# The late routing one tile later, its scatters four by four, expert rows by token, and the last sums shared by two engines

## The chip, the cores and the metric

The kernel runs on one core of a Trainium2 chip. The metric is the time of one execution on the device in microseconds (us), as the median of several runs. One execution was also recorded by the hardware profiler; the profile, the trace and all rows below are of that one.

## The reference, cut to what matters

Two layers follow each other, each a cross attention and a mixture of experts, over 16 batches of 128 tokens with 128 features. The change touches only the experts of layer 1:

```python
logits = xt @ Wr.T                        # 2048 tokens, 8 experts
scores = softmax(logits); k_scores, k_ids = top_k(scores, 2)
k_w = k_scores / (k_scores.sum(-1) + eps)
h = relu(xt @ Wg[e].T) * (xt @ Wu[e].T)   # 512 wide
out = sum over the two chosen e of k_w * (h @ Wd[e].T)
x = x + out
```

Here `xt` is x after a LayerNorm. Each token needs just two of the eight experts.

## The kernel before, in words

`x` stays in SBUF as [token t, batch n, feature]. Layer 1's experts compute only the chosen pairs of token and expert. The work on them has four stages.

**Routing.** `Route` takes the batches in four groups, (0,4), (4,8), (8,11) and (11,16). The first three are routed inside layer 1's attention; the last, five batches, is routed inside the loop over tiles of `experts_layer1`. For a group, DVE finds the two best experts (`vector_best`, `vector_hits`), counts them (`vector_counts`), PE ranks every pair by two matmuls against a triangle and ones (`tensor_rank`, L1556 and L1557) and DVE turns ranks into rows of a DRAM tensor `routed` (`vector_places`, which counts `pos_done`). GpSimd (POOL in the profile) then scatters the normalised rows, with their weight and their destination, by an indirect DMA for each batch and pick (`gpsimd_scatter`, L1434): ten for the last group. In parallel `vector_spread`, `tensor_count`, `vector_valid`, `tensor_spots`, `vector_hot`, `tensor_table` and `vector_table` work out which 128 rows of `routed` and which expert each tile takes. The first 15 tiles (`EARLY`) are full already after three groups; the table of the rest comes with the last group.

**Tiles.** There are 39 (`TILES`). SP loads the 128 rows of tile i (`load_tile`, L1968) into one of eight buffers (`RING`). Tile i may be loaded only once the result of tile i-8 is out, and tile 15 and those behind it only once all scatters have landed:

```python
if i == EARLY:
    sp.wait_ge(route.table_done, 4)
    sp.wait_ge(route.scattered, 16 * PICKS * NB)
if i >= RING:
    sp.wait_ge(y_out[i % RING], 16 * (i // RING))
```

PE turns the rows of tile i+1 (`turn_rows`, L2085), multiplies tile i by the two first weights (`up`, L2093 and L2100) and tile i-1 by the last (`down`, L2109). ACT copies the gate's weights and the turned rows and rectifies (L2157); DVE multiplies the two halves (`multiply`, L2197), copies the other weights two tiles ahead (`copy_up`, L2205) and weighs the result (`copy_down`, L2212), which counts `y_done`. POOL scatters that result to the DRAM tensor `mixed` (L2067).

**The steps of the late routing** are written into that loop by hand: `route_step(i, late)` of PE, ACT and DVE runs once ahead of `down(i-1)` or `copy_down(i-1)` (late 0) and once behind it (late 1). The ranks are taken at (4, 1) on PE. POOL puts two scatters of rankings ahead of each result's scatter from i = 6 on.

**The end.** When all results are out, SP and ACT each issue four loads of `mixed` (`load_picked`, L2022), one for each part of four batches, the last part first. DVE adds parts 0, 1 and 2 to `x` (L2250, L2252), POOL part 3 (L2074, L2076), and SP and ACT store them. `mixed` holds the row of token t of batch n and pick i at row 2048 i + 128 n + t.

Of the kernel before, what the change touches and what calls it, by code (L numbers as in the profile page):

```python
# [23 lines left out]
NB = 16  # L24
# [1303 lines left out]
class Route:  # L1328
# [62 lines left out]
    def gpsimd_constants(self, g, part):  # L1391
        iota = dict(allow_small_or_imprecise_dtypes=True)
        if part == 0:
            self.build(g, g.memset(self.before, 1.0))
            self.build(g, g.affine_select(out=self.before, in_=self.before, compare_op=ALU.is_gt, fill=0.0, base=0,
                                          pattern=[[1, P]], channel_multiplier=-1))
        if part == 1:
            self.build(g, g.memset(self.one, 1.0))
            self.build(g, g.memset(self.so_far[:, 0, :], 0.0))
            self.build(g, g.iota(self.expert_no, [[1, E]], base=0, channel_multiplier=0, **iota))  # L1400
        if part == 2:
            self.build(g, g.iota(self.first_row, [[TOK, E]], base=0, channel_multiplier=0, **iota))
            self.build(g, g.iota(self.tile_no, [[1, TILES]], base=0, channel_multiplier=0, **iota))
            self.build(g, g.iota(self.spot, [[0, 1]], base=0, channel_multiplier=1, **iota))
        if part == 3:
            self.build(g, g.iota(self.steps16, [[NB, E - 1]], base=NB, channel_multiplier=0, **iota))
            for i in range(PICKS):
                ins = g.iota(self.pay[:, i, :, D].bitcast(I32), [[T, NB]], base=i * TOK, channel_multiplier=1)
            ins.then_inc(self.ready, 1)

    def gpsimd_rstd(self, g, k):
# [569 lines left out]
def experts_layer1(nc, io, keep, out):  # L1981


    with ExitStack() as ctx:
# [33 lines left out]
                eng.wait_ge(y_out[b], 16 * ((TILES - 1 - b) // RING + 1))  # L2018

        def load_picked(eng, k, i):  # L2020
            at = i * TOK + k * GT
            eng.dma_start(picked[:, k, i, :, :], mixed[at:at + GT].rearrange("(n t) d -> t n d", t=T)  # L2022
                          ).then_inc(picked_in[k], 16)

        def store(eng, k):
            some = slice(GB * k, GB * k + GB)
# [8 lines left out]
        with nc.Block() as block:  # L2035
            @block.sync
            def _(sp):
                for i in range(AHEAD, TILES):
# [5 lines that stand above are left out]
                    load_tile(sp, keep, i)  # L2044
                every_row_out(sp)
                for k in (NG - 1, 0, 1, 2):
                    load_picked(sp, k, 0)
                sp.wait_ge(x_done, 1)
                store(sp, 0)
                sp.wait_ge(x_done, 2)  # L2050
                store(sp, 1)
                sp.wait_ge(x_done, 3)
                store(sp, 2)
                sp.wait_ge(stored, 16 * NG)

            @block.gpsimd
            def _(g):
                route.gpsimd_rstd(g, last)
                route.gpsimd_twice(g, last)
                for i in range(TILES):  # L2060
                    b = i % RING
                    if 6 <= i < 6 + route.scatters(last) // 2:
                        route.gpsimd_scatter(g, last, 2 * (i - 6))
                        route.gpsimd_scatter(g, last, 2 * (i - 6) + 1)
                    g.wait_ge(y_done, i + 1)
                    g.wait_ge(rows_in[b], 16 * (i // RING + 1))
                    g.indirect_dma_start(  # L2067
                        out=mixed, out_offset=bass.IndirectOffsetOnAxis(ap=rows[:, b, D:D + 1].bitcast(U32), axis=0),
                        in_=y[:, b, :], in_offset=None,
                        bounds_check=PICKS * TOK - 1, oob_is_err=False).then_inc(y_out[b], 16)  # L2070
                k = NG - 1
                some = x[:, GB * k:GB * k + GB, :]
                g.wait_ge(picked_in[k], 32)
                g.tensor_tensor(some, some, picked[:, k, 0, :, :], ALU.add).then_inc(last_half_added, 1)  # L2074
                g.wait_ge(last_half_added, 1)
                g.tensor_tensor(some, some, picked[:, k, 1, :, :], ALU.add).then_inc(last_x_done, 1)  # L2076

            @block.tensor
            def _(t):
# [33 lines left out]
                def route_step(i, late):  # L2113
                    if (i, late) == (1, 0):
                        route.tensor_turn(t, route_ps, last, 0, GB)
                    if (i, late) == (1, 1):
                        t.wait_ge(route.xnT_done, last + 1)
                        route.tensor_turn(t, route_ps, last, GB, 2 * GB)
                    if (i, late) == (2, 0):
                        route.tensor_logits(t, route_ps, last)  # L2120
                    if (i, late) == (4, 1):
                        t.wait_ge(route.away_done, last + 1)
                        route.tensor_rank(t, route_ps, last)
                        route.tensor_count(t, route_ps, 1)
                    if (i, late) == (6, 0):
                        route.tensor_spots(t, route_ps, 1)
                    if (i, late) == (7, 0):
                        route.tensor_table(t, route_ps, 1)
# [16 lines left out]
            @block.scalar  # L2145
            def _(a):
                def copy_rows(i):
                    a.wait_ge(rows_turned, i + 1)
                    if i >= 2:
                        a.wait_ge(upped, i - 1)  # L2150
                    a.activation(rowsT[:, i % 2, :], turn_ps[:, 0:T], ACT.Copy).then_inc(rowsT_done, 1)

                def rectify(i):
                    a.wait_ge(gated, i + 1)
                    if i >= 2:
                        a.wait_ge(innered, i - 1)
                    a.activation(relu[:, i % 2, :], g_ps[:, i % 2, :], ACT.Relu).then_inc(relued, 1)  # L2157

                def copy_gate(i):
                    wait_table(a, i)  # L2160
                    at = a.value_load(route.column_entry(i), min_val=0, max_val=(E - 1) * WIDE)
                    if i >= 2:
                        a.wait_ge(gated, i - 1)
                    a.activation(wg[:, i % 2, :], wts[:, bass.ds(at, FF)], ACT.Copy).then_inc(wg_done, 1)

                def route_step(i, late):
                    if (i, late) == (1, 0):
                        route.scalar_turned(a, route_ps, last, 0, GB)
                    if (i, late) == (1, 1):
                        route.scalar_turned(a, route_ps, last, GB, 2 * GB)  # L2170
                    if (i, late) == (3, 0):
                        route.scalar_exp(a, last)

                a.wait_ge(keep["wts_in"], 16 * 3 * E)
                copy_gate(0)
                copy_rows(0)
                for i in range(TILES):
                    if i + 1 < TILES:
                        copy_gate(i + 1)
                        copy_rows(i + 1)  # L2180
                    rectify(i)
                    route_step(i, 0)
                    route_step(i, 1)
                every_row_out(a)
                for k in (NG - 1, 0, 1, 2):
                    load_picked(a, k, 1)
                a.wait_ge(last_x_done, 1)
                store(a, NG - 1)

            @block.vector  # L2190
            def _(v):
# [22 lines left out]
                def route_step(i, late):  # L2214
                    if (i, late) == (2, 1):
                        route.vector_below(v, last, route_ps)
                    if (i, late) == (3, 1):
                        route.vector_best(v, last)
                        route.vector_hits(v, last)
                    if (i, late) == (4, 0):  # L2220
                        route.vector_counts(v, last)
                        route.vector_spread(v, last, 1)
                    if (i, late) == (4, 1):
                        route.vector_shares(v, last)
                    if (i, late) == (5, 0):
                        route.vector_places(v, last, route_ps)
                        route.vector_valid(v, route_ps, 1)
                    if (i, late) == (6, 1):
# [9 lines left out]
                for i in range(TILES + 1):  # L2238
# [5 lines left out]
                    if i:  # L2244
                        copy_down(i - 1)
                    route_step(i, 1)
                for k in range(NG - 1):
                    some = x[:, GB * k:GB * k + GB, :]
                    v.wait_ge(picked_in[k], 32)
                    v.tensor_tensor(some, some, picked[:, k, 0, :, :], ALU.add).then_inc(half_added, 1)  # L2250
                    v.wait_ge(half_added, k + 1)
                    v.tensor_tensor(some, some, picked[:, k, 1, :, :], ALU.add).then_inc(x_done, 1)  # L2252


# [105 lines left out]
```

## Time and profile before

| | us |
|---|---|
| median of 3 runs | 764.06 (762.22 to 766.56) |
| the profiled execution's own time | 767.89 |
| its span, first to last instruction | 766.2 |
| PE busy | 642.2 (84%) |
| DVE busy | 544.7 (71%) |
| ACT busy | 483.4 (63%) |
| POOL busy | 333.1 (43%) |

Times in rows are us from the span's start. The loop over tiles begins at about 619 us. The page's shares are over the whole span; what a change inside the loop is worth is read from the rows of its own stretch, from what each engine was waiting for last.

### The profile page before, as it was taken

Reading aid. Unit: us, or ns where it says so; the run is one execution under the profiler, and the core shown is the slowest. Engines: PE = TensorE matmul, PEld = TensorE weight load, DVE = VectorE, ACT = ScalarE, POOL = GpSimd, SP = SyncE. Lnnn points to the kernel's source line nnn. Section 1 sums busy time; section 2 is a strip of 40 time slices with the busy share of each in tenths; the row PEclk is TensorE's granted clock in tenths of the full one; section 3 lists DMA queues with packets and bytes.
Section 4 is the critical chain, followed back from the end, with each engine's and each line's share of the span. In section 5 each row is a group of like instructions: output and inputs, shape, how many; then the busy total and the mean of one; then the engine's idle time right before and its main releaser. Section 6 shows DMA issues by size and latency. Waiting matters only on the chain. (4 is left out here: it accounts for less than half of the span.)

```text
span 766.2 us, 16753 instructions
## 1 busy us (share of the span) xinstructions
PE 642.2 (84%) x5471; PEld 534.1 (70%) x5471; DVE 544.7 (71%) x1155; ACT 483.4 (63%) x1180; POOL 333.1 (43%) x330
## 2 busy tenths in 40 slices
PE   4468788679999999998789799988898878989990
PEld 2346566458788787886667577777677678889990
DVE  8777899876878899887454677787878745434542
ACT  2555676558787888883554688867767843435540
POOL 4456887870322133300150344557466722733332
PEclk9856999759999999999999799999989999989995
DMA  4697656120899999202000031112110011211106
GB/s 131 138 239 159 116 116 127 19 61 15 231 172 179 163 149 160 56 1 64 32 0 1 6 92 52 50 55 69 51 61 25 19 36 29 61 53 45 47 25 164
DMA packets 121601, 62.58 MB, mean 82 GB/s; under 512 B 66082, under 2 KB 109989, under 8 KB 121392
## 3 DMA queue, kind: packets, MB, share of 16 engines
q1 hardware_dynamic: 95856, 45.71, 25.9%
q10 hardware_dynamic: 23392, 11.60, 10.1%
q0 software_dynamic: 2272, 4.24, 1.7%
q8 instruction: 44, 0.72, 0.4%
q14 instruction: 37, 0.30, 0.2%
HBM read 41.11 MB, written 19.83 MB: 80 GB/s over the span
## 5 line engine op out<-in xcount | busy, mean ns | idle before, releaser
L1028 DVE TENSOR_TENSOR b_in_lo<-b_inner,b_in_hi 128x512 fp32r<-128x512 f32 x128 | 101.4, 832 | 32.0 <-ACT b_in_hi L954 31.7
L966 ACT ACTIVATE b_inner<-b_up,b_b_now 128x512 f32<-128x512 f32 x128 | 87.4, 687 | 29.4 <-PE b_up L677 27.8
L1691 POOL TENSOR_TENSOR f_prob<-f_expd,f_rtotal 128x512 f32<-128x512 f32 x64 | 66.7, 1043 | 77.3 <-DVE f_rtotal L1902 73.5
L1834 ACT ACTIVATE f_expd<-f_s,f_negmax 128x128 f32<-128x128 f32 x256 | 90.9, 379 | 11.3 <-DVE f_negmax L1894 11.3
L557 POOL TENSOR_TENSOR a_prob<-a_expd,a_rtotal 128x1024 f32<-128x1024 f32 x32 | 76.0, 2375 | 33.5 <-DVE a_rtotal L489 21.0
L954 ACT ACTIVATE b_in_hi<-b_inner 128x512 fp32r<-128x512 f32 x128 | 79.8, 632 | 0.0
L2067 POOL DMA_INDIRECT expert_rows<-d_y,qk x39 | 38.5, 988 | 72.7 <-DVE d_y L2212 67.3
L668 POOL TENSOR_TENSOR b_w_hi<-b_w,b_zeros 128x512 fp32r<-128x512 f32 x14 | 22.6, 1615 | 106.1 <-DMA b_w<-in_W_dram 69.3
L2197 DVE TENSOR_TENSOR d_innerT<-d_relu,d_u 128x512 f32<-128x512 f32 x39 | 26.8, 687 | 57.8 <-ACT d_relu L2157 38.4
L1742 PE MATMUL f_t<-ident,f_prob 128*128 128x128 f32 x256 | 42.4, 290 | 22.8 <-POOL f_prob L1691 21.9
L1834 ACT ACTIVATION_READ_ACCUMULATOR f_expd<-f_s,f_negmax 128x1 f32 x256 | 56.0, 219 | 0.0
L1742 PEld LDWEIGHTS f_t<-ident,f_prob 128*128 128x128 f32 x256 | 29.6, 146 | 35.5 <-POOL f_prob L1691 30.8
L675 PE MATMUL b_up<-b_x_hi,b_w_hi 128*128 128x512 f32 x128 | 52.1, 407 | 2.6 <-PEq L370 2.6
L522 ACT ACTIVATE a_expd<-a_s 128x1024 f32<-128x1024 f32 x32 | 32.7, 1023 | 32.0 <-PE a_s L429 31.9
L675 PE MATMUL b_down<-b_in_hi,b_w_hi 128*128 128x512 f32 x128 | 50.9, 398 | 1.3 <-DVE b_in_lo L1028 1.3
L1842 ACT ACTIVATE f_probT<-f_t 128x512 f32<-128x512 f32 x64 | 38.6, 603 | 20.8 <-PE f_t L1742 20.7
L676 PE MATMUL b_up<-b_x_lo,b_w_hi 128*128 128x512 f32 x128 | 51.2, 400 | 0.0
L677 PE MATMUL b_up<-b_x_hi,b_w_lo 128*128 128x512 f32 x128 | 51.2, 400 | 0.0
L677 PE MATMUL b_down<-b_in_hi,b_w_lo 128*128 128x512 f32 x128 | 50.6, 395 | 0.0
L676 PE MATMUL b_down<-b_in_lo,b_w_hi 128*128 128x512 f32 x128 | 50.4, 394 | 0.0
L486 DVE TENSOR_REDUCE a_total<-a_s 128x64 f32<-128x1024 f32 x32 | 39.1, 1221 | 13.6 <-ACT a_s L524 13.4
L421 PE MATMUL a_s<-qn,kn 128*128 128x64 bf16 x512 | 38.0, 236 | 12.4 <-ACT a_identr L534 7.0
(279 smaller groups left out, 1738.2 us busy)
## 6 DMA issues: line engine op xcount, KB each, us to landing
routed_rows<-b_empty ACTq DMA_DIRECT2D x1, 8385.0 KB, 108.1
b_gate_rows<-gate_rows SPq DMA_DIRECT2D x8, 1024.0 KB, 14.8
kn<-k_parts SPq DMA_DIRECT2D x16, 288.0 KB
qn<-q_parts SPq DMA_DIRECT2D x16, 288.0 KB
b_w<-in_W_dram SPq DMA_DIRECT2D x14, 256.0 KB, 16.9
qk<-routed_rows SPq DMA_DIRECT2D x39, 65.0 KB, 1.9
qk<-in_Wg_dram SPq DMA_DIRECT2D x8, 256.0 KB, 2.8
qk<-in_Wu_dram SPq DMA_DIRECT2D x8, 256.0 KB, 3.1
```

Source lines behind the costliest of these rows:

```text
L486: v.tensor_reduce(total[:, i % 2, :], s_ps[:, i % SLOTS, :, :].rearrange("p h t -> p t h"), AX.X, ALU.add).then_inc(summed, 1)
L557: g.tensor_tensor(prob[:, n % 2, :, half * HT:half * HT + HT], expd[:, i % KEPT, :, :], rtotal[:, i % 2, :].unsqueeze(1).broadcast_to([P, ...
L675: t.matmul(out, w_hi, x_hi, start=start, stop=False, **kw)
L676: t.matmul(out, w_hi, x_lo, start=False, stop=False, **kw)
L677: return t.matmul(out, w_lo, x_hi, start=False, stop=stop, **kw)
L954: a.activation(in_hi[:, k % 2, c, :], inner[:, k % 2, c, :], ACT.Copy).then_inc(in_hi_done, 1)
L966: a.activation(inner[:, k % 2, c, :], up_ps[:, c, :], ACT.Gelu, bias=b1_now[:, b, c:c + 1]).then_inc(innered, 1)
L1028: v.tensor_tensor(in_lo[:, k % 2, c, :], inner[:, k % 2, c, :], in_hi[:, k % 2, c, :].bitcast(F32), ALU.subtract).then_inc(in_lo_done, 1)
L1691: g.tensor_tensor(prob[:, q % 2, :, :], expd[:, q, :, :], rtotal[:, q, :].unsqueeze(2).broadcast_to([P, HQ, T]), ALU.mult).then_inc(probed, 1)
L1742: ins = t.transpose(t_ps[:, j, :], prob[:, q % 2, j, :], ident[:])
L1834: ins = a.activation(expd[:, q, j, :], s_ps[:, q, j, :], ACT.Exp, bias=negmax[:, q, j:j + 1], accum_out=total[:, q, j:j + 1])
L1842: a.activation(probT[:, q, :, :], t_ps[:], ACT.Copy).then_inc(probTed, 1)
```

## The change

- `tensor_rank` and `tensor_count` stand at step (5, 0) on PE, behind `up(5)` and ahead of `down(4)`, where they stood at (4, 1), behind `down(3)`.
- `vector_counts` goes directly behind `vector_hits` at (3, 1); `vector_places` and `vector_valid` move from (5, 0) to (5, 1), behind `copy_down(4)`.
- On POOL the ten ranking scatters go four ahead of the result of tile 5, four ahead of tile 6 and two ahead of tile 7.
- The row of a result in `mixed` is 2048 i + 16 t + n. The four batches of a part are then 2 KB in a row for each token, and `load_picked` reads them as such; before they were four pieces of 512 bytes.
- At the end POOL adds part 3 and then part 1, DVE parts 0 and 2; SP stores 0 and 2, ACT 3 and 1.

```diff
 def gpsimd_constants, part 3
-    ins = g.iota(self.pay[:, i, :, D].bitcast(I32), [[T, NB]], base=i * TOK, channel_multiplier=1)
+    ins = g.iota(self.pay[:, i, :, D].bitcast(I32), [[1, NB]], base=i * TOK, channel_multiplier=NB)
 def load_picked
-    at = i * TOK + k * GT
-    eng.dma_start(picked[:, k, i, :, :], mixed[at:at + GT].rearrange("(n t) d -> t n d", t=T)
-                  ).then_inc(picked_in[k], 16)
+    pick = mixed[i * TOK:i * TOK + TOK].rearrange("(t n) d -> t n d", n=NB)
+    eng.dma_start(picked[:, k, i, :, :], pick[:, GB * k:GB * k + GB, :]).then_inc(picked_in[k], 16)
 GpSimd, for each tile i
-    if 6 <= i < 6 + route.scatters(last) // 2:
-        route.gpsimd_scatter(g, last, 2 * (i - 6))
-        route.gpsimd_scatter(g, last, 2 * (i - 6) + 1)
+    for j in range(4 * (i - 5), min(4 * (i - 5) + 4, route.scatters(last))):
+        if j >= 0:
+            route.gpsimd_scatter(g, last, j)
 GpSimd, end
-    k = NG - 1
+    for at, k in enumerate((NG - 1, 1)):
...
-        g.wait_ge(last_half_added, 1)
+        g.wait_ge(last_half_added, at + 1)
 TensorE
-    if (i, late) == (4, 1):
+    if (i, late) == (5, 0):
         t.wait_ge(route.away_done, last + 1)
         route.tensor_rank(t, route_ps, last)
         route.tensor_count(t, route_ps, 1)
 ScalarE, end
+    a.wait_ge(last_x_done, 2)
+    store(a, 1)
 VectorE
     if (i, late) == (3, 1):
         route.vector_best(v, last)
         route.vector_hits(v, last)
+        route.vector_counts(v, last)
     if (i, late) == (4, 0):
-        route.vector_counts(v, last)
         route.vector_spread(v, last, 1)
...
-    if (i, late) == (5, 0):
+    if (i, late) == (5, 1):
         route.vector_places(v, last, route_ps)
         route.vector_valid(v, route_ps, 1)
 VectorE, end
-    for k in range(NG - 1):
+    for at, k in enumerate((0, 2)):
```

On PE, from the last matmul of `down(3)` on, the order before was this (L1556 to L1567 are ranks and count, L2136 the value load of the tile's column, and the row of `d_turn` begins the next tile):

```order
L2109 MATMUL d_y_ps<-qk,d_innerT 128x128
L1556 MATMUL d_route_ps<-w_first 128x40
L1557 MATMUL d_route_ps<-w_first 128x40
L1567 MATMUL d_route_ps<-w_first,d_xnT 128x1
L2136 TENSOR_LOAD w_first
L2136 ISA x2
L2085 MATMUL d_turn<-ident,qk 128x128
L2093 MATMUL d_g<-d_rowsT,d_wg 128x128 x4
L2100 MATMUL d_u<-d_rowsT,d_wu 128x128 x4
L2109 ISA
L2109 MATMUL d_y_ps<-qk,d_innerT 128x128
```

and now it is this:

```order
L2106 MATMUL d_y_ps<-qk,d_innerT 128x128
L2133 TENSOR_LOAD w_first
L2133 ISA x2
L2082 MATMUL d_turn<-ident,qk 128x128
L2090 MATMUL d_g<-d_rowsT,d_wg 128x128 x4
L2097 MATMUL d_u<-d_rowsT,d_wu 128x128 x4
L1556 MATMUL d_route_ps<-w_first 128x40
L1557 MATMUL d_route_ps<-w_first 128x40
L1567 MATMUL d_route_ps<-w_first,d_xnT 128x1
L2106 ISA
L2106 MATMUL d_y_ps<-qk,d_innerT 128x128
```

The ranks now stand behind the whole of tile 5's turn and `up`, and `down(4)` stands right behind them. Every line below L2035 of the file reads one to three less than before.

On DVE, from the end of `vector_hits` on, before (L1500 and L1502 are `vector_counts`, L1586 is `vector_spread`, L2202 to L2205 are `copy_up`):

```order
L1493 TENSOR_TENSOR w_first<-w_first 128x80
L2197 TENSOR_TENSOR d_innerT<-d_relu,d_u 128x512
L2202 TENSOR_LOAD w_first
L2202 ISA x2
L2205 ISA
L2205 COPY d_wu<-qk 128x512
L1500 TENSOR_TENSOR w_first<-w_first 128x40
L1502 TENSOR_TENSOR w_first<-w_first 128x8 x5
L1586 COPY d_xnT<-w_first 128x128
L2212 TENSOR_SCALAR d_y<-d_y_ps,qk 128x128
```

and now:

```order
L1493 TENSOR_TENSOR w_first<-w_first 128x80
L1500 TENSOR_TENSOR w_first<-w_first 128x40
L1502 TENSOR_TENSOR w_first<-w_first 128x8 x5
L2196 TENSOR_TENSOR d_innerT<-d_relu,d_u 128x512
L2201 TENSOR_LOAD w_first
L2201 ISA x2
L2204 ISA
L2204 COPY d_wu<-qk 128x512
L1586 COPY d_xnT<-w_first 128x128
L2211 TENSOR_SCALAR d_y<-d_y_ps,qk 128x128
```

The counts stand ahead of `multiply(4)`; the spread has stayed behind it and `copy_up`.

On POOL, from the first result's scatter on, before (L2067 scatters results, L1434 rankings):

```order
L2067 DMA expert_rows<-d_y,qk 4096x128 x6
L1434 DMA routed_rows<-payload,w_first 16512x130 x2
L2067 DMA expert_rows<-d_y,qk 4096x128
L1434 DMA routed_rows<-payload,w_first 16512x130 x2
L2067 DMA expert_rows<-d_y,qk 4096x128
L1434 DMA routed_rows<-payload,w_first 16512x130 x2
L2067 DMA expert_rows<-d_y,qk 4096x128
L1434 DMA routed_rows<-payload,w_first 16512x130 x2
L2067 DMA expert_rows<-d_y,qk 4096x128
L1434 DMA routed_rows<-payload,w_first 16512x130 x2
L2067 DMA expert_rows<-d_y,qk 4096x128 x29
```

and now:

```order
L2064 DMA expert_rows<-d_y,qk 4096x128 x5
L1434 DMA routed_rows<-payload,w_first 16512x130 x4
L2064 DMA expert_rows<-d_y,qk 4096x128
L1434 DMA routed_rows<-payload,w_first 16512x130 x4
L2064 DMA expert_rows<-d_y,qk 4096x128
L1434 DMA routed_rows<-payload,w_first 16512x130 x2
L2064 DMA expert_rows<-d_y,qk 4096x128 x32
```

Two results' scatters now stand between the first and the tenth ranking scatter, where four stood before. The first stands behind the result of tile 4, not 5, and the result of tile 7, which stood behind the fourth ranking scatter, stands behind the tenth.

## Rows read from the trace of the kernel before

**Rows 1.** Waits, 610 to 690 us: waiter, released by: total us, times, longest.

```profile
PE d_turn L2085 <- DMA qk<-routed_rows: 5.3, 1, 5.3
```

**Rows 2.** Timeline of PE: start, busy, operation, [idle before, released by].

```profile
639.64 0.39 PE L1556 MATMUL d_route_ps<-w_first 128*128 128x40 f32 x2 [2.68 <-DVE w_first L1502]
...
640.73 2.00 PE L2093 MATMUL d_g<-d_rowsT,d_wg 128*128 128x128 f32 x8
...
673.93 0.47 PE L2085 MATMUL d_turn<-ident,qk 128*128 128x128 f32 x1 [5.27 <-DMA qk<-routed_rows]
674.20 1.91 PE L2093 MATMUL d_g<-d_rowsT,d_wg 128*128 128x128 f32 x8
```

**Rows 3.** Table by windows: busy of each engine, then PEclk, DMA share, GB/s.

```profile
514.00:516.00 2.00, 2.00 (x27) 1.66 (x27) 1.59 (x6) 1.33 (x6) 1.97 (x2) 1.00 1.06 373
675.00:676.00 1.00, 1.00 (x7) 1.00 (x6) 0.00 (x0) 0.00 (x0) 0.00 (x0) 0.50 0.26 67
756.00:757.00 1.00, 0.00 (x0) 0.00 (x0) 0.00 (x0) 0.00 (x0) 0.98 (x1) 0.50 1.17 290
```

**Rows 4.** Timeline of DVE around the late ranks.

```profile
637.20 0.69 DVE L2197 TENSOR_TENSOR d_innerT<-d_relu,d_u 128x512 f32<-128x512 f32 x1
...
638.29 0.19 DVE L1500 TENSOR_TENSOR w_first<-w_first 128x40 f32<-128x40 f32 x1
...
639.52 0.23 DVE L1586 COPY d_xnT<-w_first 128x128 f32<-128x128 f32 x1
639.67 0.34 DVE L2212 TENSOR_SCALAR d_y<-d_y_ps,qk 128x128 f32<-128x128 f32 x1
...
645.63 0.19 DVE L1521 TENSOR_TENSOR w_first<-d_route_ps,w_first 128x40 f32<-128x40 f32 x1
...
646.67 0.16 DVE L1593 TENSOR_TENSOR w_first<-w_first 128x1 f32<-128x1 f32 x1
```

**Rows 5.** Timeline of POOL: two scatters of tiles, first and last of ten rankings.

```profile
640.78 0.97 POOL L2067 DMA_INDIRECT expert_rows<-d_y,qk  x1 [4.21 <-DVE d_y L2212]
...
649.80 0.96 POOL L2067 DMA_INDIRECT expert_rows<-d_y,qk  x1 [0.91 <-DVE d_y L2212]
651.07 1.00 POOL L1434 DMA_INDIRECT routed_rows<-payload,w_first  x1 [0.30 <-issue]
...
668.70 1.21 POOL L1434 DMA_INDIRECT routed_rows<-payload,w_first  x1 [0.31 <-issue]
```

**Rows 6.** Chain that ended last, 610 to 690 us: start, length, what.

```profile
668.70 2.54 DMA routed_rows<-payload,w_first
...
672.02 1.87 DMA qk<-routed_rows
```

**Rows 7.** Line L2067, all 39 scatters of result tiles.

```profile
DMA to landing us min/median/max: 2.1/2.3/4.1
```

**Rows 8.** Timeline of PE in layer 1's attention: three short gaps.

```profile
519.42 0.66 PE L1742 MATMUL f_t<-ident,f_prob 128*128 128x128 f32 x4 [1.28 <-POOL f_prob L1691]
...
553.67 0.38 PE L1556 MATMUL f_y<-w_first 128*128 128x32 f32 x2 [1.23 <-DVE w_first L1502]
...
556.18 1.11 PE L1742 MATMUL f_t<-ident,f_prob 128*128 128x128 f32 x4 [1.13 <-POOL f_prob L1691]
```

**Rows 9.** Chain that ended last, 740 us to the end.

```profile
748.75 2.08 DMA expert_rows<-d_y,qk
...
751.48 5.98 DMA d_picked<-expert_rows
```

**Rows 10.** Timeline of all engines, 740 us to the end.

```profile
757.06 1.26 POOL L2076 TENSOR_TENSOR x<-x,d_picked 128x512 f32<-128x512 f32 x1
757.48 1.39 DVE L2250 TENSOR_TENSOR x<-x,d_picked 128x512 f32<-128x512 f32 x1 [9.51 <-DMA d_picked<-expert_rows]
...
761.66 0.69 DVE L2252 TENSOR_TENSOR x<-x,d_picked 128x512 f32<-128x512 f32 x1
```

**Rows 11.** Timeline of DVE in layer 0's experts, beside four additions on POOL.

```profile
290.91 6.91 DVE L1028 TENSOR_TENSOR b_in_lo<-b_inner,b_in_hi 128x512 fp32r<-128x512 f32 x4
```

More of the change, by code:

```diff
@@ L2050, in _ @@
                 sp.wait_ge(x_done, 2)
-                store(sp, 1)
-                sp.wait_ge(x_done, 3)
                 store(sp, 2)
@@ L2070, in _ @@
                         bounds_check=PICKS * TOK - 1, oob_is_err=False).then_inc(y_out[b], 16)
-                k = NG - 1
-                some = x[:, GB * k:GB * k + GB, :]
-                g.wait_ge(picked_in[k], 32)
-                g.tensor_tensor(some, some, picked[:, k, 0, :, :], ALU.add).then_inc(last_half_added, 1)
-                g.wait_ge(last_half_added, 1)
-                g.tensor_tensor(some, some, picked[:, k, 1, :, :], ALU.add).then_inc(last_x_done, 1)
+                for at, k in enumerate((NG - 1, 1)):
+                    some = x[:, GB * k:GB * k + GB, :]
+                    g.wait_ge(picked_in[k], 32)
+                    g.tensor_tensor(some, some, picked[:, k, 0, :, :], ALU.add).then_inc(last_half_added, 1)
+                    g.wait_ge(last_half_added, at + 1)
+                    g.tensor_tensor(some, some, picked[:, k, 1, :, :], ALU.add).then_inc(last_x_done, 1)
             @block.tensor
@@ L2250, in _ @@
                     v.tensor_tensor(some, some, picked[:, k, 0, :, :], ALU.add).then_inc(half_added, 1)
-                    v.wait_ge(half_added, k + 1)
+                    v.wait_ge(half_added, at + 1)
                     v.tensor_tensor(some, some, picked[:, k, 1, :, :], ALU.add).then_inc(x_done, 1)
```

## The prediction

> **What bounds the kernel now.** I read the waits of the stretch in which the late routing runs, then the timelines of PE, DVE and POOL there, and last the chain at the end of the program. In the loop over tiles PE sets the pace, except at two places. The long one is 5.3 us in which PE waits for the rows of tile 15 [rows 1]; the matmuls behind it run at PEclk 0.50, the lower of the clock's two levels (1.2 GHz of 2.4), and the first eight take 1.91 us [rows 2, 3]. The short one is 2.68 us ahead of the ranks, where PE waits for the counts; the eight of the next tile take 2.00 us [rows 2]. What PE waits for at tile 15 is a chain on POOL: ten ranking scatters from 651.07 to 668.70, with four results' scatters between them and no idle time but the 0.30 us between two [rows 5], then 2.54 us until the last has landed, then the load of tile 15, which lands at 673.89 [rows 6]. So what counts is when POOL is through, not how early PE gets there. At the end, the last result lands at 750.83, both queues load 2 MB, the last load that DVE waits for lands at 757.46 [rows 9], and the last addition ends at 762.35 [rows 10].
>
> **Ranks one tile on.** PE no longer idles in front of them. The counts take 1.21 us (638.29 to about 639.50) and now begin where `multiply(4)` began, at 637.20 [rows 4], so they are ready at 638.4; `up(5)` begins at once and covers that. Two waits take its place. `tensor_count` needs the spread, which stays behind `multiply(4)` and `copy_up` and so keeps its time, 639.52 plus 0.23; `down(4)` needs `copy_down(3)`, 639.67 plus 0.34 [rows 4], so it begins at about 640.1. PE has done `up(5)` and the ranks at about 639.1 and idles 0.8 us. Behind `up(6)` it waits for `valid`: `multiply(5)`, `copy_up` and `copy_down(4)` stand ahead of `places` now; laid end to end from 640.8 they give `places` at 642.2 and, with the 1.20 us from its start to the end of `valid` [rows 4], `valid` at 643.4, some 0.5 us after PE is ready. PE loses 1.3 us where it lost 2.68 of idle, 1.6 of slow matmuls (2.00 against the 1.1 they take at full clock, twice) and 0.5 of starts: it gets to tile 14 about 3.5 us earlier, at 665.2 instead of 668.66. By itself this is worth nothing, as it only lengthens the wait for tile 15.
>
> **Scatters.** POOL starts on a result 0.77 us after DVE has weighed it (639.67 + 0.34 to 640.78 [rows 4, 5]). `copy_down(4)` ends at 642.24, so its scatter runs from 643.0 to 644.0, `pos_done` comes at 643.1, and the first ranking scatter starts at 644.3 instead of 651.07. Before, 13 starts took 17.63 us, 1.36 each [rows 5]. The tenth now is 11 starts on, at 659.2. But tile 15 may be loaded only when the result of tile 7 is out as well, and that stands one start behind it: 660.6, landed 2.3 us later [rows 7] at 662.9. That is the new last condition, against 671.24 (668.70 + 2.54) before: **8.3 us earlier**. Rows are there 2.65 us later [rows 6], at 665.6. Tile 14's, whose load waits for the result of tile 6 three starts earlier, are there by 661.5, about when PE wants them. The results that queue up (tiles 7 to 13) come out every 1.36 us against a tile's 2.8 and have caught up by tile 13; no buffer of the ring of eight is missed. With bounds of 1.28 and 1.45 us a start, and a landing of 2.1 to 4.1 [rows 7], the term is 5.6 to 9.4.
>
> **Clock.** PE now idles about 0.4 to 1 us ahead of tile 15, not 5.3. A lone gap of 1.28 us in the attention leaves the four transposes behind it at 0.66 us; one of 1.13 us which came 2.5 us behind one of 1.23 left them at 1.11 [rows 8]. A gap of under 1.3 us that stands alone is what I expect here, so the clock stays up, and the slow tile (two groups of eight at 1.91 against 1.1, and part of the next) is saved: **1.9 us**, at worst 0.
>
> **Rows by token.** The iota that writes the destinations has as many elements as before: nothing. A result's scatter writes the same 128 pieces of 512 bytes, now 8 KB apart or more; I price that at nothing, because the ranking scatters, whose rows also lie far apart, land in 2.54 us against 2.1 to 2.3 [rows 6, 7, 9], and keep +1.8 us (up to 4.1) for the range. The loads at the end read 2 KB pieces. Pieces of 512 bytes move at 290 GB/s at the full DMA share of 1.17, the weights' loads of 2 KB at 373 at 1.06 [rows 3]. So each part of 0.5 MB takes 1.4 us instead of 1.8. Part 0, the second to be loaded, had landed 6.6 us after the last result (757.46 - 750.83), which is two parts and 3.0 us ahead of them; with these 3.0 kept, the parts land at about 4.4 (part 3), 5.8 (0), 7.2 (1) and 8.6 (2). The bound on the other side is no change: 4.8, 6.6, 8.4 and 10.2.
>
> **The sums.** Before, the last addition ended 11.5 us behind the last result. POOL now does four additions of 1.26 us and DVE four of 0.69, and they hinder each other: DVE's first took 1.39 us, beside one of POOL's, and ended 0.55 us behind it [rows 10]; four on DVE took 6.91 us beside four on POOL, 1.73 a pair [rows 11]. From 4.4 POOL adds part 3 until 7.05, DVE's first ends at 7.6 and POOL begins part 1 at 7.2; the two pairs of 1.73 take until 10.7 at best, and DVE's last of part 2 ends at about 11.2: **0.3 us earlier**. Without any hindrance it would be 10.0 (+1.5); with loads no faster 12.6 (-1.1).
>
> The Trainium skill, "SBUF — State Buffer", section "Who interferes with whom", says that a DVE instruction with two SBUF inputs and a GpSimd one that reads SBUF take an exclusive lock, and the second fully blocks. By that the additions left when part 3 is done would follow each other, and the sum would be 9.4 us and not 10.5 (the second rival). The 1.39 us agree in kind, but a pair took 1.73 us and not 1.95, the two durations laid end to end.
>
> **The sum.** 8.3 + 1.9 + 0.3 = 10.5 us. The profiled execution took 767.89 us, 3.8 above the median of the runs, and would take 757.4; I take the same off the median: 764.06 - 10.5 = **753.6 us**.
>
> **Rivals.**
> - *POOL is through later and the clock falls after all* (0.16): two short waits at ranks and valid follow each other as closely as the two of the attention, so the clock falls there, `copy_down(4)` is 1 us late, and with it all scatters; or the results land in 3 us or more. For it: the row of 1.11 us [rows 8]. Then 7.0 + 0 + 0.3: 756.8.
> - *The sums are done one after the other* (0.12): four of DVE's at 0.69 and two of POOL's at 1.26 [rows 10], one behind the other from 7.05, end at 12.3, not 11.2. The tail loses 0.8: 8.3 + 1.9 - 0.8, 754.7. For it: POOL's share is doubled and DVE's first was held a whole operation; against: 1.73.
> - *Nothing waits any more* (0.12): starts at 1.28, no gap at tile 15, a tail without hindrance: 9.4 + 1.9 + 1.5, 751.3.
> - *The change doesn't do what it says* (0.04): the ranks wait where they did, since the spread keeps its time, and POOL's first scatter comes 4 us later than I put it, at 648. Then 4.6 + 0 + 0.3: 759.2.
> - *Slower* (0.02): rows 8 KB apart make each result's scatter land late. It is on the path twice, at tile 7 and at the end, so it takes the gain of 10.5 away at 5.3 us more for each, a landing of 7.6 instead of 2.3; at 9.5 the time is 768. For it: no row here writes with that step. Against: 39 landings have a longest of 4.1 [rows 7].
>
> **How the numbers follow.** The forecast has 0.54 and its own range from 751.8 to 755.8. To leave out no more than 2 in 10 I take in most of the first rival and of the third: 750.4 to 758.0. A measurement of this kernel tells 0.5%, 3.8 us, from no change; all cases but the last lie beyond it, the fourth by 1 us only. Faster by more 0.95, within 0.03, slower 0.02.
>
> **What would show it.** The first ranking scatter at about 644.3 and the tenth at 659 in the timeline of POOL; PE's wait for tile 15 at 0.4 to 1.5 us, released by a load that followed the result of tile 7; PEclk 1.00 in the tiles behind it; the first picked addition on POOL about 4.4 us after the last result, and DVE's last ending about 11. If PE's wait at tile 15 is over 2.5 us, or the result's landing over 3, the sum is wrong in its first term; if the loads show 290 GB/s again, in its last.

## The result, and the profile after

| | before | changed |
|---|---|---|
| median, first measurement | 764.45 us (8 runs, 761.18 to 767.10) | 757.40 us (8 runs, 756.42 to 760.68) |
| ratio, first measurement | | 0.9916 (95%: 0.9890 to 0.9942) |
| median, measured again | 763.35 us (23 runs) | 754.86 us (6 runs) |
| ratio, measured again | | 0.9887 (0.9846 to 0.9928) |
| profiled execution, time and span | 767.89, 766.2 us | 758.89, 757.2 us |

The changed kernel is faster by 7.0 us in the first measurement and 8.5 in the second, where 10.5 were forecast; both intervals leave out 1.000, so a gain of about 1% is clear. Both medians (757.40 and 754.86) lie within the forecast's range of 750.4 to 758.0 us and above its 753.6. The profiled execution is 9.0 us shorter.

The waits of the loop over tiles, of the changed kernel, against [rows 1]:

```profile
PE d_turn L2082 <- DMA qk<-routed_rows: 1.2, 1, 1.2
...
PE d_route_ps L1567 <- DVE d_xnT L1586: 0.5, 1, 0.5
```

The wait for tile 15 went from 5.3 to 1.2 us and is still released by the load; the ranks' 2.68 us [rows 2] became 0.49 in front of the count. The timeline of PE, against [rows 2]:

```profile
638.35 0.31 PE L1556 MATMUL d_route_ps<-w_first 128*128 128x40 f32 x2
...
639.38 0.38 PE L1567 MATMUL d_route_ps<-w_first,d_xnT 128*128 128x1 f32 x2 [0.49 <-DVE d_xnT L1586]
...
665.74 0.33 PE L2082 MATMUL d_turn<-ident,qk 128*128 128x128 f32 x1 [1.22 <-DMA qk<-routed_rows]
665.90 1.06 PE L2090 MATMUL d_g<-d_rowsT,d_wg 128*128 128x128 f32 x8
```

The ranks start right behind `up(5)`, only the count (L1567) waits for the spread, and behind the wait for tile 15 the first eight matmuls take 1.06 us, not 1.91. The table by windows (columns as in [rows 3]) shows the clock there, and the rate of the loads at the end:

```profile
666.00:668.00 2.00, 2.00 (x20) 2.00 (x19) 0.04 (x1) 1.24 (x3) 0.97 (x1) 1.00 0.24 67
747.00:748.00 1.00, 0.00 (x0) 0.00 (x0) 0.97 (x2) 0.00 (x0) 1.00 (x1) 0.50 1.04 399
```

PEclk is 1.00 and the loads of 2 KB pieces move 399 GB/s. The timeline of POOL, against [rows 5]:

```profile
642.61 0.97 POOL L2064 DMA_INDIRECT expert_rows<-d_y,qk  x1 [1.28 <-DVE d_y L2211]
643.88 0.97 POOL L1434 DMA_INDIRECT routed_rows<-payload,w_first  x1 [0.30 <-issue]
...
657.92 0.97 POOL L1434 DMA_INDIRECT routed_rows<-payload,w_first  x1 [0.30 <-issue]
659.20 0.98 POOL L2064 DMA_INDIRECT expert_rows<-d_y,qk  x1 [0.30 <-issue]
```

The first ranking scatter starts at 643.88, the tenth at 657.92, the result of tile 7 at 659.20: 12 starts in 15.3 us, 1.28 each, where 1.36 were taken. The chain that ended last, against [rows 6]:

```profile
659.20 2.37 DMA expert_rows<-d_y,qk
...
662.37 3.32 DMA qk<-routed_rows
```

It runs through the result of tile 7, as forecast, and 2.37 us until that has landed; but the load of tile 15 takes 3.32 us, not 1.87. At the end of the program, from the start of the last result's scatter:

```profile
738.55 0.97 POOL L2064 DMA_INDIRECT expert_rows<-d_y,qk  x1 [0.82 <-DVE d_y L2211]
...
745.39 1.25 POOL L2071 TENSOR_TENSOR x<-x,d_picked 128x512 f32<-128x512 f32 x1 [5.87 <-DMA d_picked<-expert_rows]
746.61 0.69 DVE L2249 TENSOR_TENSOR x<-x,d_picked 128x512 f32<-128x512 f32 x1 [8.83 <-DMA d_picked<-expert_rows]
746.72 1.70 POOL L2073 TENSOR_TENSOR x<-x,d_picked 128x512 f32<-128x512 f32 x1
747.34 1.63 DVE L2251 TENSOR_TENSOR x<-x,d_picked 128x512 f32<-128x512 f32 x1
748.38 1.70 POOL L2071 TENSOR_TENSOR x<-x,d_picked 128x512 f32<-128x512 f32 x1
...
749.28 1.36 DVE L2249 TENSOR_TENSOR x<-x,d_picked 128x512 f32<-128x512 f32 x1 [0.31 <-DMA d_picked<-expert_rows]
750.16 1.59 POOL L2073 TENSOR_TENSOR x<-x,d_picked 128x512 f32<-128x512 f32 x1
750.67 1.63 DVE L2251 TENSOR_TENSOR x<-x,d_picked 128x512 f32<-128x512 f32 x1
```

Last addition at 752.30, which is 13.75 us behind the start of that scatter; before it was 13.60 (748.75 to 762.35, [rows 9, 10]). The span ends 4.9 us after it, before 3.85. So the tail, from the start of the last result's scatter to the end of the span, is 1.2 us longer than before.

**How the kernels are compared below.** The loop over tiles starts at 619.6 and 619.3 us in the two first profiles, but at 611.7 to 620.4 in the twelve of the experiments, whatever the kernel; the code ahead of it is the same in all of them. I therefore read each profile from the first turn of tile 0 to the end of the span, which repeats to 0.2 us in the two kernels that were profiled twice. All columns but the last are in us. Kernels without a ratio ran once, or are the kernel before. Experiments 9 and 11 lost 1.5 us at tile 0 (see experiment 11), which is in their first column.

| kernel | first turn to last result's scatter | to last addition | to end of span | sum | wait for tile 15 | ratio of medians (95%) |
|---|---|---|---|---|---|---|
| before | 129.1 | 13.6 | 3.9 | 146.6 | 5.3 | |
| before again | 129.3 | 13.6 | 3.8 | 146.6 | 5.3 | 1.0006 (0.998 to 1.003) |
| layout alone | 129.2 | 13.0 | 3.8 | 146.0 | 5.3 | 0.9995 (0.997 to 1.002) |
| ranks alone | 125.7 | 13.7 | 3.8 | 143.3 | 5.3 | |
| scatters alone | 122.4 | 13.7 | 3.8 | 139.9 | 0.9 | |
| routing alone | 119.6 | 13.6 | 3.9 | 137.1 | 1.6 | 0.9834 (0.979 to 0.988) |
| changed | 119.3 | 13.8 | 4.9 | 137.9 | 1.2 | 0.9916 (0.989 to 0.994) |
| changed again | 119.3 | 13.6 | 4.8 | 137.7 | 1.2 | 0.9887 (0.985 to 0.993) |
| changed, sums undone | 119.7 | 13.0 | 3.9 | 136.5 | 1.6 | 0.9883 (0.985 to 0.992) |
| changed, store of part 1 left out | 119.6 | 13.6 | 4.9 | 138.1 | 0 | |
| changed, sum of part 1 left out | 119.8 | 11.9 | 4.4 | 136.0 | 1.7 | |
| changed, 12 buffers | 119.3 | 13.7 | 4.9 | 137.9 | 0 | |
| 12 buffers, ten scatters, sums undone | 117.8 | 12.8 | 3.9 | 134.5 | 0 | 0.9812 (0.977 to 0.985) |
| the same, all sums on DVE | 117.8 | 12.7 | 3.9 | 134.4 | 0 | 0.985 (0.979 to 0.991) |

### The profile page after: what moved, and what is told of

Same layout as the page of the kernel before. It is cut to its first block and busy times, and to the rows that moved or that the text cites. A ratio compares the mean times of both kernels' runs of the same rounds, so it can differ in the third digit from the quotient of the medians.

```text
span 757.2 us, 16752 instructions
## 1 busy us (share of the span) xinstructions
PE 634.4 (84%) x5471; PEld 527.1 (70%) x5471; DVE 544.1 (72%) x1153; ACT 483.6 (64%) x1180; POOL 335.4 (44%) x332
## 3 DMA queue, kind: packets, MB, share of 16 engines
q1 hardware_dynamic: 93792, 45.45, 26.1%
## 5 line engine op out<-in xcount | busy, mean ns | idle before, releaser
L1028 DVE TENSOR_TENSOR b_in_lo<-b_inner,b_in_hi 128x512 fp32r<-128x512 f32 x128 | 99.1, 814 | 32.5 <-ACT b_in_hi L954 32.3
L1889 DVE COPY_PREDICATED_SCALAR f_s<-f_mask,f_fill 128x512 f32 x64 | 48.0, 750 | 0.3
```

What stands on the lines that cost most here:

```text
L1028: v.tensor_tensor(in_lo[:, k % 2, c, :], inner[:, k % 2, c, :], in_hi[:, k % 2, c, :].bitcast(F32), ALU.subtract).then_inc(in_lo_done, 1)
L1889: v.copy_predicated(s_ps[:, q, :, :], mask[:, n % 2, :].unsqueeze(1).broadcast_to([P, HQ, T]), fill[:].unsqueeze(2).broadcast_to([P, HQ, T ...
```

## The experiments

**1 and 2. Both kernels once more.** No edit.

> The kernel before, unchanged, as a second profile of it. The change moved the profiled execution by 9.0 us (767.89 to 758.89) and the median by 7.0. Theory A: the first profile of the kernel before was at the slow end of its executions, and what varies lies ahead of the loop over tiles; then a second profile differs from the first by up to 4 us in the start of the loop (first turn of tile 0 at 619.6), while the wait for tile 15 is again 5 to 5.5 us. Theory B: what varies is the wait for tile 15 itself, then it differs by 1 to 3 us between the two profiles. Median ratio 1.000 within 0.003 in both.

Measured: 146.6 us from the first turn to the end in both profiles of the kernel before, ratio 1.0006. The timeline of PE in the second profile of the kernel before, first turn and turn behind the wait for tile 15:

```profile
617.58 0.30 PE L2085 MATMUL d_turn<-ident,qk 128*128 128x128 f32 x1 [0.80 <-PEq L1666]
...
671.86 0.48 PE L2085 MATMUL d_turn<-ident,qk 128*128 128x128 f32 x1 [5.34 <-DMA qk<-routed_rows]
```

The loop starts 2.05 us earlier than in the first profile and the wait is the same. Theory A holds: what varies lies ahead of the loop.

> The changed kernel, unchanged, as a second profile. Theory A: the load of tile 15 took 3.3 us in the first profile, 1.4 more than the median of all loads, since a fetch of instructions of 16 KB came between; it is 3.3 again where that fetch is tied to the program's place, and the wait for tile 15 is again 1.2 us. Theory B: it was chance, then the load takes 1.9 us and there is no wait for tile 15 at all. Either way the last addition ends 11.5 to 12.0 us after the last result has landed, and the span ends 4.9 us after it. Ratio to the kernel before 0.990 to 0.993.

Measured: the same two rows of the changed kernel's second profile:

```profile
611.66 0.30 PE L2082 MATMUL d_turn<-ident,qk 128*128 128x128 f32 x1 [0.79 <-PEq L1666]
...
658.15 0.33 PE L2082 MATMUL d_turn<-ident,qk 128*128 128x128 f32 x1 [1.23 <-DMA qk<-routed_rows]
```

The loop starts 7.6 us earlier than in its first profile (611.66 against 619.29), and the wait is 1.23 us again, the load of tile 15 3.25. So the slow load was no chance of the first profile. In both profiles, and in those of experiments 3, 5 and 10, a fetch of instructions of 16 KB (a DMA queue of its own) falls into the time of the load, which takes 3.2 to 3.7 us. In experiments 7 and 9 the fetch begins ahead of the load, which takes 1.8 and 2.2. That the fetch is what delays the load is argued from this, not shown: no run moved the fetch by itself.

**3. Sums undone.** The changed kernel with the last sums as before.

```diff
-                for at, k in enumerate((NG - 1, 1)):     # GpSimd
+                k = NG - 1
-                for at, k in enumerate((0, 2)):          # VectorE
+                for k in range(NG - 1):
```

> The changed kernel with the last sums as before: POOL adds part 3 alone, DVE parts 0, 1 and 2, SP stores these. Theory A (sharing them costs, since POOL's two more additions hold up DVE's and two stores then start together): DVE's last addition ends about 10.5 us after the last result instead of 11.7, and the span ends 3.9 us after it instead of 4.9; 2 us faster than the changed kernel, ratio to the kernel before 0.988 to 0.990. Theory B (the loads set the tail, whoever adds): within 0.5 us of the changed kernel.

Measured: 1.8 us less behind the last result (16.8 against 18.4 and 18.7), 0.4 us more at tile 15, together 1.3 us. In sum that lies between the two theories; the parts are theory A's, with the end of the span 3.9 us behind the last addition as said, and the last addition 10.9 us behind the last result, where 10.5 was said. The end of its timeline:

```profile
743.36 1.63 DVE L2251 TENSOR_TENSOR x<-x,d_picked 128x512 f32<-128x512 f32 x1
...
745.62 0.69 DVE L2251 TENSOR_TENSOR x<-x,d_picked 128x512 f32<-128x512 f32 x1
746.23 0.68 DVE L2249 TENSOR_TENSOR x<-x,d_picked 128x512 f32<-128x512 f32 x1
746.95 0.69 DVE L2251 TENSOR_TENSOR x<-x,d_picked 128x512 f32<-128x512 f32 x1
```

With POOL through after part 3, DVE's additions take 0.68 and 0.69 us in a row; only the one beside POOL's (L2251 at 743.36) takes 1.63. In the changed kernel three of DVE's four take 1.36 to 1.63. The medians can't tell this kernel from the changed one (0.9883 and 0.9887).

**4. Layout alone.** The kernel before with the iota and `load_picked` of the change.

> The kernel before with the rows of results by token alone. Theory A: nothing moves in the loop (wait for tile 15 again 5.3 us, landings of results 2.1 to 2.4), and the loads at the end read pieces of 2 KB at 350 to 400 GB/s instead of 290; part 0 is there 6.0 us after the last result instead of 6.6, DVE ends at 10.5 to 11 instead of 11.5: faster by 0.5 to 1 us, ratio 0.998 to 1.000. Theory B: rows 8 KB apart land later, landings over 3 us and the kernel slower by 1 to 3 us.

Measured: theory A. The layout takes 0.6 us off the last addition and changes nothing in the loop; a result's scatter lands in 2.08 us at the end as before, so rows 8 KB apart cost nothing.

**5 to 7. The routing, whole and in halves.** The kernel before with the edits of the change to ranks and scatters; with those to PE's and DVE's steps alone; with that to POOL's loop alone.

> The kernel before with the ranks one tile on and the scatters four by four alone. The five profiles so far start the loop over tiles anywhere from 611.7 to 619.6 us, whatever the kernel, so each is measured from the first turn of tile 0 to the end of the span: 146.6 us for the kernel before, twice, 137.9 and 137.7 for the changed one, 146.0 with the layout alone. Theory A (the routing gives all, layout 0.6 more, the shared sums take 1.8 back): 136.7 to 137.0 here. Theory B (the layout is needed for the routing's gain): 139 or more.

> The kernel before with the ranks, counts and places moved alone, scatters two by two from tile 6. Theory A (POOL's chain bounds, and the ranks only let it start earlier): the first ranking scatter 3.4 us earlier from the loop's start, the wait for tile 15 still about 5 us, since PE gains as much, and PEclk falls behind it as before; 142.5 to 143.2 from the first turn to the end. Theory B (PE's own 4 us are the gain): the wait for tile 15 shrinks, and the time is the same 143 with a wait of 1 to 2 us.

> The kernel before with the scatters four by four from tile 5 alone, ranks where they were. Theory A: the tenth ranking scatter and the result of tile 7 start 3.5 to 4 us earlier, PE is as late as before and so waits 1.3 to 2.7 us at tile 15 instead of 5.3; the clock stays up below about 1.5 us; 141 to 143.6 from the first turn to the end, so that this and the ranks together give more than the sum of the two, the clock being the rest. Theory B: each gives half of the whole, 141.7.

Measured: 137.1, 143.3 and 139.9 us from the first turn to the end, so 9.5, 3.3 and 6.7 off. The first is theory A to 0.1 us. In the second the ranks' wait is gone, PE comes earlier, and waits as long as before; the turn behind the wait:

```profile
664.49 0.47 PE L2085 MATMUL d_turn<-ident,qk 128*128 128x128 f32 x1 [5.30 <-DMA qk<-routed_rows]
```

Its ranking scatters start 3.6 us earlier (27.9 behind the first turn instead of 31.4), and that is all the kernel gets: theory A, again to 0.1 us. The third did better than both theories said:

```profile
663.89 0.33 PE L2085 MATMUL d_turn<-ident,qk 128*128 128x128 f32 x1 [0.85 <-DMA qk<-routed_rows]
```

The first ranking scatter is 2.3 us earlier, the tenth 5.7, since one result's scatter less stands ahead of the first and two less stand between the two; the load of tile 15 lands 4.7 us earlier, PE waits 0.85, and the turn at 0.33 us shows the clock up. That is 4.7 of the wait and 1.9 of the clock: the clock's part comes with the scatters alone, which I had put at the edge. So the two halves add up to 10.0 and give 9.5 together, with no bonus. That comparison is not clean: the load of tile 15 took 3.7 us in the whole, with a wait of 1.6 us behind it, and 1.8 in the scatters alone. Routing alone, at 137.1, is already 0.7 us faster than the whole change.

**8 and 12. No wait, and no sums on POOL.** Twelve buffers, all ten ranking scatters ahead of the result of tile 5, last sums as before; then all sums on DVE, part 3 first.

```diff
-RING = 8
+RING = 12
+                    if i == 5:
+                        for j in range(route.scatters(last)):
+                            route.gpsimd_scatter(g, last, j)
```

> The changed kernel with last sums as before, twelve buffers for rows and results instead of eight, and all ten ranking scatters ahead of the result of tile 5, so that the load of tile 15 waits for the tenth ranking scatter alone. Theory A (the result of tile 7 is the last condition of the load of tile 15, 1.3 us behind the tenth ranking scatter): no wait for tile 15 at all, and 1.2 to 1.7 us off the 136.5 of the kernel with last sums as before: 134.8 to 135.3 from the first turn to the end, ratio to the kernel before 0.984 to 0.987. Theory B (PE is held by something else there): 136 or more.

Measured: 134.5 us, 12.1 less than the kernel before, ratio 0.9812, and by these rows 3.3 less than the changed kernel. Against sums undone it gains 2.0 us, a little more than theory A said; twelve buffers and the ten scatters in a row were not tried apart from each other here. The turn of tile 15 on PE follows that of tile 14 after 2.79 us, with no idle time ahead of either:

```profile
662.69 0.27 PE L2084 MATMUL d_turn<-ident,qk 128*128 128x128 f32 x1
...
665.48 0.27 PE L2084 MATMUL d_turn<-ident,qk 128*128 128x128 f32 x1
```

> The kernel with twelve buffers, ten scatters in a row and rows by token, with all eight last additions on DVE, part 3 first, none on POOL. Theory A (POOL's additions cost DVE more than they save): eight additions of 0.67 us from the landing of part 3 on, or two behind the landing of part 2, last addition 12.1 to 12.4 us after the start of the last result's scatter instead of 12.8: 133.8 to 134.2 from the first turn to the end, ratio 0.981 to 0.985. Theory B (half the work on POOL is worth its hindrance): 134.5 or more.

Measured: 134.4 us; the last addition is 0.14 us earlier, not 0.4 to 0.7, and the ratio, 0.985 (0.979 to 0.991), can't be told from the one above. The sum lies between the two theories, and neither's reason shows: POOL's two additions of part 3 neither cost nor save anything.

**9 and 10. What lengthens the tail.** The changed kernel without the store of part 1; and with that store, but part 1 added by nobody.

```diff
-                a.wait_ge(last_x_done, 2)
-                store(a, 1)
```

```diff
-                for at, k in enumerate((NG - 1, 1)):
+                for at, k in enumerate((NG - 1,)):
```

> The changed kernel without the store of part 1 (that quarter of the output is left out). In the changed kernel the span ends 4.8 to 4.9 us after the last addition, 3.8 to 3.9 in those with last sums as before. Theory A (POOL's part 1 and DVE's part 2 are ready within 0.6 us of each other, and their two stores share the DMA engines): 3.8 to 3.9 here, the last addition still 13.6 to 13.8 us after the start of the last result's scatter; 136.7 to 137.0 from the first turn of tile 0 to the end. Theory B (something else of the end takes the 1 us): 137.7 to 137.9.

Measured: last addition 13.55 us behind the last scatter's start, and the span still ends 4.9 us after it. Theory A fell: without the second store the end comes no earlier. (The sum is 138.1, 1.5 of it from tile 0.) The instructions of the end of the block by line (start after "first and last"; POOLq is POOL's queue), first without the store, then the changed kernel, then the kernel before:

```profile
L2034 POOLq DRAIN  x1: 5706/5706/5706, 747.7 to 747.7; - x1
...
L2034 SPq COMPARE_BRANCH  x1: 41/41/41, 752.2 to 752.2; - x1
```

```profile
L2034 POOLq DRAIN  x1: 5706/5706/5706, 750.1 to 750.1; - x1
...
L2034 SPq COMPARE_BRANCH  x1: 41/41/41, 755.0 to 755.0; - x1
```

```profile
L2035 POOLq DRAIN  x1: 5379/5379/5379, 757.0 to 757.0; - x1
...
L2035 SPq COMPARE_BRANCH  x1: 41/41/41, 764.7 to 764.7; - x1
```

DRAIN is the instruction with which an engine ends the block; then it meets the others at a barrier. SP is through with its stores at the COMPARE_BRANCH, at 752.2, 755.0 and 764.7. POOL's drain starts within its last addition and is over at 747.7 + 5.7 = 753.4 and 750.1 + 5.7 = 755.8, after SP both times. Before, it was over at 757.0 + 5.4 = 762.4, ahead of SP, and so hidden. POOL's last additions ended at 749.33, 751.75 and 758.32, so the drain ends 4.1 us behind them in all three. What SP waits for at the end, without the store, in the changed kernel and in the kernel before (L2034 and L2035 <- PEq is the barrier):

```profile
SPq L2034 <- DMA out_dram<-x: 1.9, 1, 1.9
SPq L2034 <- PEq L2034: 1.2, 1, 1.2
```

```profile
SPq L2034 <- DMA out_dram<-x: 2.3, 1, 2.3
SPq L2034 <- PEq L2034: 0.8, 1, 0.8
```

```profile
SPq L2035 <- DMA out_dram<-x: 1.9, 1, 1.9
...
SPq L2035 <- PEq L2035: 0.2, 1, 0.2
```

The second store costs SP 0.4 us, and the barrier's wait takes the same 0.4 off again: both times the span ends 5.4 to 5.5 us behind POOL's last addition, whatever SP does. So the drain alone sets the end of the changed kernel.

> The changed kernel in which nobody adds part 1 (its loads and its store stay; the output lacks that sum). Theory A (POOL's two more additions hold DVE's up by one port): the last addition ends 12.0 to 12.4 us after the start of the last result's scatter instead of 13.6 to 13.8, only the landing of part 2 (10.7) and two additions of 0.69 being left; DVE's additions of part 2 take 0.69 and not 1.36 and 1.63. Theory B (DVE waits for the loads): 13.4 or more.

Measured: last addition 11.89 us behind the last scatter's start; theory A, and 0.1 us earlier than it said. The span ends 4.4 us after it: POOL's drain is over at 752.0, ahead of SP at 753.0, and it is the stores, for which SP waits 2.5 us and not 1.9, that cost the 0.5 us against the kernel before. DVE's two additions of part 2:

```profile
748.72 0.69 DVE L2248 TENSOR_TENSOR x<-x,d_picked 128x512 f32<-128x512 f32 x1 [0.29 <-DMA d_picked<-expert_rows]
749.45 0.69 DVE L2250 TENSOR_TENSOR x<-x,d_picked 128x512 f32<-128x512 f32 x1
```

They take 0.69 each, and the landing of part 2 is what they wait for. Beside POOL they took 1.36 and 1.63.

**11. Twelve buffers alone.** The changed kernel with `RING = 12`.

> The changed kernel with twelve buffers for rows and results instead of eight, scatters still four, four and two. Theory A (the result of tile 7, behind the tenth ranking scatter, is the last condition of tile 15's load): rows are there 1.3 us earlier, PE's wait for tile 15 is gone, 1.2 us less from the first turn to the end, 136.5 to 136.7. Theory B (the tenth ranking scatter lands as late, or the load is slow by itself): 137.2 or more.

Measured: no wait for tile 15, but 137.9 us. This execution (and that of experiment 9) lost 1.5 us at tile 0, where the granted clock fell behind the gap at the loop's start (PEclk 0.50 from 619 to 622 us here, 1.00 throughout in the changed kernel); the first matmuls of the loop:

```profile
619.26 1.94 PE L2090 MATMUL d_g<-d_rowsT,d_wg 128*128 128x128 f32 x8
620.99 1.67 PE L2097 MATMUL d_u<-d_rowsT,d_wu 128*128 128x128 f32 x8
```

They take 1.94 and 1.67 us, 1.12 and 1.06 in the changed kernel, and all that follows is 1.5 us late against the first turn (first ranking scatter 26.1 behind it, not 24.6). Without that, 136.5: theory A's figure. But experiment 9, with eight buffers and the same late start, has no wait either, as its load of tile 15 took 2.2 us. In experiment 11 the load of tile 15 had a fetch in it and took 3.0 us, and PE still didn't wait, since the load started about 1.2 us earlier than it would have behind the result of tile 7. So that result costs PE its wait only together with the slow load: with a load of 1.9 us there would have been none in the changed kernel either, as 659.20 + 2.37 + 0.80 + 1.9 is 664.3, and PE was ready at 664.5. This last sum is worked out, not run.

## Why the prediction was right or wrong

**The loop: right.** 8.3 + 1.9 = 10.2 us were forecast and 9.9 came (129.1 and 129.3 to 119.3 us from the first turn to the last result's scatter). First ranking scatter forecast at 644.3 less the 0.3 us by which this loop starts earlier, measured 643.88; load behind the result of tile 7; wait 0.4 to 1 us, measured 1.2; clock up, as said. The wait of 0.5 us for `valid` did not come. Two errors of this part nearly cancelled, which is luck: starts took 1.28 us, not 1.36, 1 us in 12 of them, and the load of tile 15 took 3.3 us, not 1.9.

**The tail: wrong in sign.** Forecast 0.3 us earlier, measured 1.0 to 1.2 us later (18.4 to 18.7 us from the start of the last result's scatter to the end of the span, 17.4 before). Two steps of the prediction failed.

The larger one is a term that it put at nothing without a reason. Its sum for the tail runs from last addition to last addition, "11.2: 0.3 us earlier", and leaves the 3.8 to 3.9 us behind the last addition as they were. The runs showed 4.8 to 4.9 there. POOL's drain ends 4.1 us behind POOL's last addition; it had been over 2.3 us ahead of SP, and POOL's two additions of part 1 made it the last at the barrier. That is 1.0 us of the 1.4 that the tail missed, and experiment 9 shows that the second store has no part in it.

The smaller one is the step "two pairs of 1.73 take until 10.7 at best, and DVE's last of part 2 ends at about 11.2". The last addition ended 11.7 us behind the last result in the first profile and 11.5 in the second. The price of a pair was not too low. In the first profile part 3 landed 0.3 us later than forecast, and POOL's second addition of it, taken at 1.26 us, was itself held by DVE's first and took 1.70. In the second profile part 1 landed 7.6 us behind the last result, not 7.2, and POOL waited for it (part 1's first addition):

```profile
740.63 1.73 POOL L2071 TENSOR_TENSOR x<-x,d_picked 128x512 f32<-128x512 f32 x1 [0.67 <-DMA d_picked<-expert_rows]
```

The other landings were priced well: parts 3, 0 and 2 at 4.7, 6.0 and 8.6 us behind the last result in the first profile and 4.3, 5.8 and 8.5 in the second, forecast 4.4, 5.8 and 8.6; layout alone gave 0.6. The shared sums cost 1.6 to 1.8 us of the tail against sums undone.

The Trainium skill's rule on the exclusive lock between DVE's two-input operations and GpSimd's ("SBUF — State Buffer", "Who interferes with whom") agrees with the rows. From 748.38 on in the changed kernel's timeline the two engines take strict turns: each addition of POOL's ends 1.11 us behind DVE's last one (748.97 to 750.08, 750.64 to 751.75), and each of DVE's 0.55 us behind POOL's (750.08 to 750.64, 751.75 to 752.30). A pair takes 1.66 us, not the 1.95 of the two durations laid end to end, and a little under the 1.73 of [rows 11]. So the rival *The sums are done one after the other* had the mechanism and the sign right; its 0.8 us for the tail came from too many operations left (four of DVE's, where three were) at too high a price each, and from leaving the drain out as well, so that it lies near the measured 1.0 to 1.2 partly by luck.

**The median: 3.5 us short in the first measurement, 2.0 in the second.** From the rows the change is worth 8.8 us (146.6 to 137.8), 1.1%, where 10.5 were forecast: of the 1.7 missing, 0.3 are in the loop and 1.4 in the tail. The second measurement's interval holds 8.8 us (a ratio of 0.9885); the first one's, which begins at 0.9890, just misses it. Why the first shows 1.8 us less than the rows stays open: the start of the loop lay between 611.7 and 620.4 us in executions of the same code ahead of it, and none of these runs says why. The first rival, a clock that falls at the ranks, did not come, but a fall at tile 0, which I had not thought of, shows up in two of the fourteen profiles.

## What to carry to other kernels

Follow a wait to the queue whose own order makes it, and count the instructions ahead of the one that is waited for: with the scatters alone, 2.3 us came from one result less ahead of the first (its start, and the 0.9 us for which POOL waited for it) and most of the other 3.4 from two less between the first and the tenth. What PE got back at the ranks only lengthened its wait; ranks alone gained what POOL's earlier start gave. Work handed to another engine at the very end has to be priced with that engine's way to the end of the block, and with the turns that the two engines take where they meet. Where executions differ by more than the change, read both profiles from the same instruction.

## What the runs showed of the hardware

- GpSimd's drain at the end of the block ended 4.0 to 4.1 us behind its last operation, be it an addition or an indirect DMA (experiment 12); DVE's ended with its last addition and ScalarE's took 0.16 us.
- A GpSimd addition of 1.26 us and a DVE one of 0.69, both with two SBUF inputs, take turns when they meet: 1.66 us a pair, DVE's ending 0.55 us behind GpSimd's and GpSimd's 1.11 behind DVE's.
- Loads in pieces of 2 KB moved 391 and 399 GB/s in the changed kernel's two full microseconds, those in pieces of 512 bytes 289 to 292 in the kernel before. An indirect scatter of 128 rows of 512 bytes at the end landed in 2.08 us with rows next to each other and with rows 8 KB apart.
- A lone gap of PE of 1.2 to 1.7 us left the granted clock at its upper level at tile 15 in five profiles. One of 1.37 at the start of the loop, behind one of 0.8, brought it down in two of fourteen profiles and not in the other twelve, with the same instructions ahead.
- The load of tile 15 (65 KB) took 3.0 to 3.7 us in the six profiles in which an instruction fetch of 16 KB fell into it, and 1.8 and 2.2 in two in which the fetch came ahead of it. The cause is not shown.
